# One loop pass for 31 images on TensorE, a pass per image on the other engines

## The edit

`images` gets a parameter `at_once`. With it the loop goes over images in steps of `at_once`, the body holds that many images written out one after the other, and the images that do not fill a pass are written out ahead of the loop. Only TensorE asks for 31; 62 looped images are then two passes, and none is added ahead of the loop. The hint on the loop's back edge is dropped where `at_once` is over 1. The matmuls, their order and every wait are the same; the image number in a wait becomes `first + k`, with k fixed in the code.

```diff
-        def images(eng, prologue, slot, epilogue):
+        def images(eng, prologue, slot, epilogue, at_once=1):
+            rounds = (NI - 2) // at_once
+            alone = max(NI - 2 - rounds * at_once, 0) + 1
             prologue()
-            for p in range(NP):
-                slot(0, p, False, NI > 1)
-            if NI > 2:
-                with nc.Fori(1, NI - 1, engines=(eng.engine,), hint_back_edge=True) as b:
-                    for p in range(NP):
-                        slot(b, p, True, True)
+            for b in range(alone):
+                for p in range(NP):
+                    slot(b, p, b > 0, NI > b + 1)
+            if NI > 2 and rounds:
+                with nc.Fori(alone, alone + rounds * at_once, at_once, engines=(eng.engine,),
+                             hint_back_edge=at_once == 1) as first:
+                    for k in range(at_once):
+                        for p in range(NP):
+                            slot(first + k, p, True, True)
...
-            images(pe, prologue, slot, epilogue)
+            images(pe, prologue, slot, epilogue, at_once=31)
```

## The program it belongs to

```python
h = tok(x)                    # 16x16 patches of a 224x224 image: 196 tokens, 768 -> 256, + bias + position
h = h + attn(layernorm(h))
h = h + ffn(layernorm(h))

def attn(x):                  # gated delta rule, 16 value heads, 8 key heads, head size 64
    beta, g = sigmoid(x @ W_b), -exp(A_log) * softplus(x @ W_a + dt_bias)
    q, k, v = split(silu(causal_conv4(x @ W_qkv)))
    q, k = l2norm(repeat(q)) / 8, l2norm(repeat(k))
    # for each token t, state S:
    S = S * exp(g_t);  S = S + k_t (v_t - k_t S) * beta_t;  o_t = q_t S
    return (rmsnorm(o) * norm_w * silu(x @ W_z)) @ W_out

def ffn(x):                   # shared expert + experts whose top-2 weight truncates to 1
    return relu(x @ Ws1)**2 @ Ws2 + sum_e trunc(prob_e) * relu(x @ W1_e)**2 @ W2_e
```

## Where the time went without the edit

| what | value |
|---|---|
| median of 3 runs | 6799.96 us |
| the profiled execution | 6827.38 us, its span 6825.6 us |
| TensorE matmul busy | 6316.5 us, 93% of the span, 84738 instructions |
| TensorE weight load busy | 5253.0 us, 77%, 84738 instructions |
| VectorE busy | 5368.1 us, 79% |
| ScalarE busy | 3370.7 us, 49% |
| GpSimd busy | 3428.0 us, 50% |
| mean granted TensorE clock | 0.956 of 2.4 GHz |
| chain that ended last | PE 88%, issue 5%, ACT 4%, DVE 2% |

### Profiler output for the unedited kernel

The page is one execution under the profiler, slowest core; times in us unless marked ns, Lnnn a source line. Parts: engine busy times, 40 slices in busy tenths (PEclk is TensorE's granted clock), DMA queues, the critical chain, the costliest instruction groups (busy, mean ns, idle before and its releaser), DMA issues.

```text
span 6825.6 us, 243139 instructions
## 1 busy us (share of the span) xinstructions
PE 6316.5 (93%) x84738; PEld 5253.0 (77%) x84738; DVE 5368.1 (79%) x16029; ACT 3370.7 (49%) x10370; POOL 3428.0 (50%) x9220
## 2 busy tenths in 40 slices
PE   4999999999999999999999999999999999999998
PEld 3777877877777777777777777777777777777776
DVE  3877877878888778778788787787787887877875
ACT  2545545545455455455455454554554555545543
POOL 1545545555555455555555554554555555545543
PEclk7999999999999999999999999999999999999997
DMA  2222222222222222222222222222222222222221
GB/s 67 44 47 50 46 45 47 46 50 44 48 48 44 49 47 46 45 52 43 48 44 49 48 44 49 47 44 46 47 47 49 44 49 48 45 49 48 44 41 33
DMA packets 1367782, 318.71 MB, mean 47 GB/s; under 512 B 1326170, under 2 KB 1339380, under 8 KB 1366614
## 3 DMA queue, kind: packets, MB, share of 16 engines
q1 hardware_dynamic: 1366998, 306.02, 22.6%
HBM read 158.11 MB, written 147.78 MB: 45 GB/s over the span
## 4 chain that ended last, share of the span: by engine, by line
PE 88%; issue 5%; ACT 4%; DVE 2%; DMA 0%; POOL 0%; SPq 0%; ACTq 0%; DVEq 0%; POOLq 0%
PE bank L541 13%; PE bank L467 11%; PE bank L543 9%; PE bank L649 7%; PE bank L520 6%; PE bank L478 6%; PE bank L434 5%; PE bank L631 5%; PE bank L605 4%; PE bank L597 3%; PE bank L530 3%; PE bank L490 2%; PE bank L508 2%; PE bank L641 2%; PE bank L623 2%
## 5 line engine op out<-in xcount | busy, mean ns | idle before, releaser
L1283 DVE SCALAR_TENSOR_TENSOR yc<-bank,conv_w,yc 128x193 f32<-128x193 f32 (+2 forms) x3072 | 1051.5, 411 | 244.0 <-ACT yc L847 235.9
L1091 POOL TENSOR_TENSOR inv_tmp<-lanes,inv 56x14 f32<-56x14 f32 (+6 forms) x3584 | 1096.3, 306 | 260.9
L1096 POOL TENSOR_TENSOR inv<-inv,inv_tmp 56x14 f32<-56x14 f32 (+6 forms) x3584 | 1002.2, 280 | 281.2
L467 PE MATMUL bank<-hT,w_qkv 128*128 128x196 f32 x4096 | 888.8, 365 | 0.2 <-issue 0.2
L1102 POOL TENSOR_TENSOR oss<-oss,eps_head 98x8 f32<-98x8 f32 x256 | 51.1, 200 | 1552.1 <-DVE oss L1407 1552.1
L467 PEld LDWEIGHTS bank<-hT,w_qkv 128*128 128x128 f32 x4096 | 759.5, 212 | 24.1 <-issue 0.5
L921 ACT ACTIVATE w_<-bank 34x256 f32<-34x256 f32 x512 | 193.8, 378 | 1126.8 <-PE bank L597 1126.8
L847 ACT ACTIVATE yc<-bank,conv_w 128x196 f32<-128x196 f32 x1024 | 376.3, 418 | 488.5 <-PE bank L467 479.2
L856 ACT ACTIVATE gs<-mask,g 98x98 f32<-98x98 f32 x2048 | 596.6, 365 | 8.0 <-DVE g L1230 6.8
L541 PE MATMUL bank<-xn,mp 64*64 64x64 f32 x8192 | 576.4, 220 | 4.4 <-DMA xt<-inverses 2.4
L541 PEld LDWEIGHTS bank<-xn,mp 64*64 64x64 f32 x8192 | 519.6, 136 | 77.9 <-issue 77.9
(11 more groups left out here) (172 smaller groups left out, 16733.6 us busy)
## 6 DMA issues: line engine op xcount, KB each, us to landing
blocks<-mp SPq DMA_DIRECT2D x512, 150.1 KB
xT<-in_x SPq DMA_DIRECT2D x64, 588.0 KB, 4.4
xn<-inverses SPq DMA_DIRECT2D x256, 128.0 KB
xt<-inverses SPq DMA_DIRECT2D x256, 128.0 KB
inverses<-inv SPq DMA_DIRECT2D x512, 56.0 KB
lanes<-blocks SPq DMA_DIRECT2D x256, 56.0 KB
h_kept<-h_new SPq DMA_DIRECT2D x64, 196.0 KB
h<-h_kept SPq DMA_DIRECT2D x64, 196.0 KB
```

The lines of the kernel that those rows point to most:

```text
L467: mm = pe.matmul(bank[4 + half][:, r * T:(r + 1) * T], w_qkv[:, k, tile * 128:(tile + 1) * 128], hT[:, k, :], start=(k == 0), stop=(k == K ...
L1091: nc.gpsimd.tensor_tensor(taken, over(low[:, j + 1:, j], j, 2), over(x[:, j, 0:j], n, 1), ALU.mult).then_inc(sem["inv_step"], 1)
L1096: nc.gpsimd.tensor_tensor(x[:, j + 1:, 0:j], x[:, j + 1:, 0:j], taken, ALU.subtract).then_inc(sem["inv_step"], 1)
L1283: V.scalar_tensor_tensor(yc[:, tile, late:], bank[4 + half][:, r * T:(r + 1) * T - late], w, yc[:, tile, late:], ALU.mult, ALU.add).then_i ...
```

## Measured

The edit saved 4.8% of the run time.

The changed kernel takes 6473.64 us (median, 6469.95 to 6479.59) against 6801.49 us for the kernel before: ratio 0.9521, 95% interval 0.9504 to 0.9537. That is 328 us less, more than twice the 140 us forecast.

The account below looks back on a forecast made before the run. The prediction took TensorE, busy 93% of the span, to bound the kernel. Its terms summed as 6800 - 180 (stalls removed) + 3 (remaining back edge) + 36 (other engines' back edges), about 6660 us, 8 in 10 between 6620 and 6735.

Parts of the forecast that it names:

- TensorE bounds the kernel, and the stall at the head of the pass lies on its path: At L508, first instruction of a loop pass: TensorE's 60 unexplained waits, 153.9 us, are on the path and nearly all go.
- The stalls just ahead of the end of the pass belong to the same fetch: At L597, just ahead of the pass end: 25.9 us of unexplained TensorE stalls look like the same fetch and go too.
- the 180 counted: TensorE's unexplained stalls at L508 and L597 together: about 180 us taken off the time.
- The one back edge that stays costs some 3 us: At the jump left in TensorE's loop: unhinted, it may cost some 3 us, as one does now.
- The change can only move idle time: On TensorE: the change touches no matmul, so all it can move is TensorE's idle time.
- The other engines' own back edges come to light, 36 us: TensorE's waits for VectorE or ScalarE: their back edges, hidden so far, return 0.6 us for each of 60 images, 36 us.
- Straight code of about 6 MB may starve the fetch, about 6860 us: In dense small matmuls: late code packets, two 1.6 us stalls per image, lose 198 us over 62 images; slower given 0.05.

## Review

### Why the prediction was wrong

**The main cause.** Each jump back of TensorE's loop cost twice: about 2.6 us without instructions, and then matmuls at 1.2 GHz in place of 2.4, because the granted clock had fallen during the stall. The prediction counted the first only. In the profiles, TensorE's idle time fell by 165.9 us and its busy time by 189.4 us, for the same 84738 matmuls, as the mean granted clock rose from 0.956 to 0.986. (Against a profile of the one-image loop without its hint, an execution of 6805 us, the two are 173.2 and 160.1 us: about half of the gain each.) At one jump the clock went from 1.00 to 0.50 across 3.1 us of idle time and was back about 3 us later, and four transposes that take 0.60 us elsewhere took 1.08 us. That the idle time is what lowers the clock was shown without the jumps: with 31 images written out per pass and a wait of 2.4 us put at the head of each image, the kernel took 6746.1 us, 272 us over the changed kernel, with 138.3 us more of matmul busy time. With a wait of 1.0 us there it took 6546.0 us, and the busy time rose by 22.4 us only. The clock fell within or just behind each of the 63 long waits, and at five of the 63 image heads of the kernel with the short ones. By the Trainium skill, "TensorE: Matmul & The Clock Gate", Part 1, the lower clock is the default state and activity releases it; these two kernels agree, since between them only the GpSimd operation waited for differed, and with it the length of the idle time.

**"TensorE bounds the kernel, and the stall at the head of the pass lies on its path": right.** The waits there fell from 153.9 to 3.1 us. The time followed the jumps: 6801 us with 61, 6674.3 us with 30 (two images per pass), 6473.6 us with one.

**"The stalls just ahead of the end of the pass belong to the same fetch": mostly right.** They fell from 25.9 to 7.2 us. Both together gave 169.5 us of the 180 counted.

**"The one back edge that stays costs some 3 us": right for its stall,** which was 3.07 us; its slow matmuls were again left out.

**"The change can only move idle time": wrong, the step that failed.** The argument ran that no matmul is touched, so TensorE's busy time is fixed. Busy time also depends on the clock, and 189.4 us of it went. The profile before held the sign of this: a mean clock of 0.956 on an engine that is 93% busy means 6825.6 x (1 - 0.956)/0.5, some 600 us, at the lower level (1.2 GHz), and the group of four matmuls behind the stall ran for 1.08 us. After, by the same sum, 181 us are at the lower level. Half of the 420 us between is 210 us, near the 189.4 us found (part of the time at the lower level is idle). The size of this term was in the profile before, though not how much of it belonged to the jumps.

**"The other engines' own back edges come to light, 36 us": wrong in size.** TensorE's two waits for ScalarE were 199.9 us before (109.7 + 90.2) and 200.7 us after. The wait for transfers of the inverses grew, from 2.4 to 8.5 us. VectorE went from 80% to 85% busy in a middle stretch without holding TensorE up. In all, the waits that nothing explains fell by 173 us (185.3 to 12.3) and TensorE's idle time by 165.9, so some 7 us came back, not 36. What the other engines' loops do to their own streams was not traced.

**"Straight code of about 6 MB may starve the fetch, about 6860 us": did not happen.** TensorE's waits that nothing explains, taken together, are 12 us in the whole span after the change; the fear was 198 us more. The queue that fetches code moved less, 701 packets against 765, which is 64 fewer for 60 fewer jumps. By the Trainium skill, "Runtime: NRT & Kernel Launch", Instruction fetch mechanics, fetch runs ahead in sequence and a taken branch out of the blocks that are held has to fetch its target first; the packet counts agree. The dropped hint had no part: without it alone the kernel took 6799.5 us, ratio 1.0002.

**What stays open.** A jump at one image per pass cost 5.5 us (328/60), a plain gap of 2.4 us 4.3 us (272/63). In the profiles, TensorE's idle time per jump is 2.8 us (165.9/60) and per gap 2.3 us (143.8/63), and the longer matmuls come to 3.2 us per jump (189.4/60; 2.7 without the hint) and 2.2 us per gap (138.3/63). Why the matmuls lose more behind a jump, and whether the jump does something to them beyond its idle time, stays open. With two images per pass a jump cost 6.9 us with 4.1 us of stall; why that stall is longer wasn't tried. What decides whether the clock falls within the idle time or behind it, and at which few of the short waits, wasn't found. The profiled spans differ by 355.3 us and the timed runs by 328 us, so the split of the gain into idle and busy is the profile's.

### What to carry to other kernels

In this kernel, which TensorE bounds, idle gaps of 2.4 and 2.6 us cost 1.8 and 2.1 times their length. On another such kernel, don't price a gap at its length alone: look at the granted clock in the windows behind it, and at one group of matmuls there against the same group elsewhere. A hardware loop's jump back on the bounding engine can be such a gap, and writing out more passes on that engine alone removes it, while the others keep their short loops. Gaps of 1 us at the same place cost little more than they last (72/63 = 1.15 us).

### What the runs showed of the hardware

- A jump back stalled TensorE for 2.6 us on average at one image per pass (153.9 us in 60), 2.8 us without the hint (170.6 in 61), and 4.1 us at two images per pass (122.4 in 30).
- An idle time of 2.43 us at each image head brought the clock from 2.4 to 1.2 GHz, within the gap (44 of 63) or up to 3 us behind it (19). In the window ahead of the one at 1993.7 us TensorE was busy 3.14 of 3.70 us. Idle times of 1.0 us mostly left the clock at 2.4 GHz: with them it fell at five of 63 image heads, one of these the jump that is left, with 2.8 us of idle time.
- TensorE ran straight code of 31 images per pass with 12 us of unexplained waits in 6470.3 us, 3.1 of them at the one jump.
